# Cross attention's softmax denominators: column sums on TensorE in two pieces of 256 columns at every second step instead of four pieces of 128 at successive steps

## The chip, the cores and the metric

The program runs on one NeuronCore of a Trainium2 chip. The metric is the device time of one execution in microseconds (us); lower is better. The engines are named as in the profile: PE is TensorE (matmuls), PEld its weight loads, DVE is VectorE, ACT is ScalarE, POOL is GpSimd, SP is SyncE, whose queue issues the DMAs.

## What is computed

One decoder layer in fp32: self attention, cross attention to a context of 2048 tokens, and a small feed-forward part, each behind a layer norm. The change touches cross attention alone:

```python
def _L0_xattn_ref(q, k, v, w_q, w_k, w_v, w_o, mask):      # q: (2, 1024, 512); k = v = ctx: (2, 2048, 512)
    N_HEAD = 16
    D_K = D_MODEL // N_HEAD                                  # 32
    ...
    attn = jnp.einsum('bhqd,bhkd->bhqk', qh / temperature, kh)
    attn = jnp.where(mask[:, None, :, :] == 0, NEG, attn)
    attn = jax.nn.softmax(attn, axis=-1)
    out = jnp.einsum('bhqk,bhkd->bhqd', attn, vh)
    ...
    return out @ w_o.T
```

## The kernel before

`cross_attention` receives the projected queries, keys and values from memory and handles four heads at a time. Two batches times four groups of heads give 8 iterations (`it`), and the 1024 queries of an iteration are taken in two blocks of 512 (`f`). So there are 16 **query blocks**. A block walks over the 2048 keys in 16 **steps** `j` of 128 keys; over an iteration the steps are counted as `s` = 0 to 31. Tiles of this stage have names that begin with d_ in the trace.

The engines share a step like this. PE computes the scores of two steps ahead, `scores(s + 2)` (line 1450): for the four heads, whose operands lie in four groups of 32 partitions, three rounds of matmuls (high times high, low times high, high times low parts) into d_sc. Two heads share one pair slot d_sc of two banks, and there are three slots for two pairs a step. Then PE multiplies the exponentials of step s with the values, `values(s)` (line 1464, into d_ops), four heads side by side in groups of 32 output columns. Each fp32 matmul appears in the trace as two passes, so that a step's four are written "x8". ACT turns a pair slot into exponentials (line 1537, two activations of 128x1024 a step, d_p). DVE adds up the exponentials of 13 of the 16 steps' tiles with the first (line 1561 at j = 1, then line 1564, d_acc), and steps 6 and 11 (`on_pe`) are left out of these adds.

The softmax denominators, d_dps, come from matmuls with a block of ones (line 1472): they sum d_p of step 6, d_p of step 11 and d_acc over the 128 keys of a tile. Each of these three sources has 512 columns for each of four heads, and PE sums them in quarters of 128 columns, one quarter in a step: step 6's at steps 6 to 9, step 11's at steps 11 to 14, and d_acc's at steps 0 to 3 of the next block. After the last one DVE copies the sums out (`collect_sums`, d_den), SP sends them through memory into another shape and back, DVE inverts them (`invert`, d_fewi), SP spreads the inverse, and DVE multiplies it into the block's output (`quotient`, d_o, line 1582). These three stand in DVE's queue behind the adds of j = 3, 8 and 13 of the next block. At the end of a block DVE copies d_ops out (`collect`, line 1569), and the next block's `values` wait for that, since d_ops is a single buffer.

The order on each engine is the order in which the code is written; nothing is scheduled. Two waits tie PE and ACT together. An activation waits until its pair's scores are done. And a pair's scores wait in `slot_free` until the activation that read the same slot three pairs ago is done; the second pair of `scores(s + 2)` thus waits for the activation of the first pair of step s + 1:

```python
r = group(par, s, pair)
if r >= NS:
    pe.wait_ge(s_pr, exps_done(i, r - NS))
```

Of the kernel before, what the change touches and what calls it, by code (L numbers as in the profile page):

```python
# [26 lines left out]
JT = L // P  # L27
HALF = 512
# [39 lines left out]
def decoder_layer(nc, x, ctxT, mask, wqkv, wo_xwqT, bo, qk_scale, xwkvT, xwoT,  # L68
# [5 lines left out]
    with top:  # L74
# [40 lines left out]
        def project_outputs(o, w, tail):  # L115
            with ExitStack() as weights:
# [15 lines left out]
            ("ffn_wout", [P, D]), ("ffn_bout", [P, D]))]  # L132
        s_ffn = sem("ffn_loads")
        cross_attention(nc, sem, q2_dram, k2_dram, v2_dram, attn2T_dram, sum2_dram, rsum2_dram, ones, xwoT, wo_raw, xwo,
                        (norm2_q, norm2_k, mask_min, flags), (win, bin_, w1, b1, w2, b2, wout, bout), ffn_tiles, s_ffn)
        def rows(i, c):
# [1172 lines left out]
def cross_attention(nc, sem, q2_dram, k2_dram, v2_dram, attn2T_dram, sum2_dram, rsum2_dram, ones, xwoT, room, xwo,  # L1309
                    flag_data, ffn_drams, ffn_tiles, s_ffn):  # L1310

    with ExitStack() as ctx:
        def sb(name, shape, dt=F32):
            return ctx.enter_context(nc.sbuf_tensor(name, shape, dt))
# [5 lines left out]
        NP = 8  # L1320
        probs = [sb(f"d_p{i}", [P, 4 * HALF]) for i in range(NP)]
        acc = [sb(f"d_acc{f}", [P, 4 * HALF]) for f in range(NH)]
# [23 lines left out]
        ITS, STEPS = B * GROUPS, NH * JT  # L1346
        PAIR_STEPS = 2 * 2 * STEPS
        on_pe = [6, 11]
        QUARTER = HALF // 4
        on_dve = [j for j in range(1, JT) if j not in on_pe]  # L1350
        ADDS = len(on_dve)

        def group(par, s, pair):

            return 2 * STEPS * par + 2 * s + pair

        def exps_done(i, r):

            return NS + PAIR_STEPS * i + r + 1

        def added(it, f, j):

            return NP + NH * ADDS * it + ADDS * f + on_dve.index(max(j, 1)) + 1
# [63 lines left out]
        @block.tensor  # L1427
        def _(pe):
            pe.nop().then_inc(s_pv, NP)
            pe.nop().then_inc(s_pd, NH * len(on_pe))  # L1430

            def scores(i, par, s, nth=None, first=False):
                f, j = divmod(s, JT)
                if s == 0:
                    pe.wait_ge(s_kq[par], 64 * nth)
                def slot_free(pair):
# [3 lines that stand above are left out]
                    elif not first:  # L1440

                        pe.wait_ge(s_pr, exps_done(i - 1, max(q for q in range(PAIR_STEPS) if q % NS == r % NS)))

                for c, (k, q) in enumerate(((k_hi, q_hi), (k_hi, q_lo), (k_lo, q_hi))):
                    for h in range(4):
                        if c == 0 and h % 2 == 0:
                            slot_free(h // 2)
                        own = slice(h * DK, (h + 1) * DK)
                        slot = sc_ps[group(par, s, h // 2) % NS]
                        last = pe.matmul(slot[:, (h % 2) * HALF:(h % 2 + 1) * HALF], k[par][own, j * P:(j + 1) * P],  # L1450
                                         q[par][own, f * HALF:(f + 1) * HALF], start=(c == 0), stop=(c == 2))
                        if c == 2 and h % 2 == 1:
                            last.then_inc(s_sc, 1)

            def values(i, par, s, nth):
                it = 2 * i + par
                f, j = divmod(s, JT)
                if s == 0:
                    pe.wait_ge(s_v[par], 16 * nth)
                pe.wait_ge(s_pr, exps_done(i, group(par, s, 1)))  # L1460
                if j == 0:
                    pe.wait_ge(s_osb, NH * it + f + 2)
                for h in range(4):
                    last = pe.matmul(o_ps[32 * h:32 * h + 32, :], v_sb[par][:, j, 32 * h:32 * h + 32],  # L1464
                                     probs[s % NP][:, h * HALF:(h + 1) * HALF],
                                     start=(j == 0), stop=(j == JT - 1), skip_group_check=True)
                last.then_inc(s_pv, 1)

            def ones_quarter(source, k, start, stop):
                cols = slice(k * QUARTER, (k + 1) * QUARTER)  # L1470
                for h in range(4):
                    last = pe.matmul(den_ps[32 * h:32 * h + 32, cols], ones[:, 0:32],
                                     source[:, h * HALF + k * QUARTER:h * HALF + (k + 1) * QUARTER],
                                     start=start, stop=stop, skip_group_check=True)
                return last

            def probs_quarter(it, f, at):

                for first in on_pe:
                    k = at - first  # L1480
                    if 0 <= k < 4:
                        if at == on_pe[0]:
                            pe.wait_ge(s_dsb, NH * it + f + 2)
                        last = ones_quarter(probs[(JT * f + first) % NP], k, at == on_pe[0], False)
                        if k == 3:
                            last.then_inc(s_pd, 1)

            def sums_quarter(it, f, k):
                if k == 0:
                    pe.wait_ge(s_acc, added(it, f, on_dve[-1]))  # L1490
                last = ones_quarter(acc[f], k, False, k == 3)
                if k == 3:
                    last.then_inc(s_den, 1)

            def body(i, first, last):
                for par in range(2):
                    it = 2 * i + par
                    for s in range(STEPS):
                        if s + 2 < STEPS:
                            scores(i, par, s + 2)  # L1500
                        elif not (last and par == 1):
                            scores(i + par, 1 - par, s + 2 - STEPS, nth=i + 1 + par)
                        values(i, par, s, i + 1)
                        f, at = divmod(s, JT)
                        probs_quarter(it, f, at)
                        if at < 4 and f == 1:
                            sums_quarter(it, 0, at)
                        if at < 4 and f == 0 and not (first and par == 0):
                            sums_quarter(it - 1, 1, at)

            for s in range(2):
                scores(0, 0, s, nth=1, first=True)
            body(0, True, False)
            with pe.Fori(1, ITS // 2 - 1) as i:
                body(i, False, False)
            body(ITS // 2 - 1, False, True)
            for k in range(4):
                sums_quarter(ITS - 1, 1, k)

        @block.scalar  # L1520
        def _(act):
# [26 lines left out]
        def _(dve):  # L1548
# [22 lines left out]
            def collect_sums(it, f):  # L1571
                dve.wait_ge(s_den, NH * it + f + 1)
                dve.tensor_copy(den_sb[f][:], den_ps[:]).then_inc(s_dsb, 1)

            def invert(it, f):
                dve.wait_ge(s_few, 16 * (NH * it + f) + 16)
                dve.reciprocal(few_inverse[f][:], few_sums[f][:]).then_inc(s_inv, 1)

            def quotient(it, f):
                dve.wait_ge(s_rb, 64 * (NH * it + f) + 64)  # L1580
                dve.wait_ge(s_osb, NH * it + f + 3)
                dve.tensor_tensor(o_sb[f][:], o_sb[f][:], r_bc[f][:], ALU.mult).then_inc(s_quot, 1)

            def finish(it, f, j):
                if j == 3:
                    collect_sums(it, f)
                if j == 8:
                    invert(it, f)
                if j == 13:
                    quotient(it, f)  # L1590

            def body(i, first):
                for par in range(2):
                    it = 2 * i + par
                    for j in on_dve:
                        add(i, par, 0, j)
                        if not (first and par == 0):
                            finish(it - 1, 1, j)
                    collect(it, 0)
                    for j in on_dve:  # L1600
                        add(i, par, 1, j)
                        finish(it, 0, j)
                    collect(it, 1)
# [690 lines left out]
```

## Time and profile before

| what | us |
|---|---|
| three runs, median (lowest to highest) | 1904.29 (1901.24 to 1905.86) |
| the profiled execution, its own time | 1902.68 |
| its span in the trace | 1900.8 |
| PE busy | 1766.9 |
| DVE busy | 1278.9 |
| ACT busy | 1088.7 |

The span runs from the first to the last recorded instruction; the profiled execution lies 1.88 us above its span and 1.61 us below the median of the three runs. Cross attention takes the stretch from 1205 to 1757 us. Times in the trace's rows are starts in us from the span's start and durations in us; matmuls overlap, so that the distance between starts tells more than a duration.

### The profile page before, as it was taken

The page shows a single profiled execution, that of the slowest core. Times are in us where ns is not written, and L with a number is a line of the kernel's source. Part 1 is how long each engine was busy: PE and PEld are TensorE (multiplying, and loading weights), DVE is VectorE, ACT ScalarE, POOL GpSimd, SP SyncE. Part 2 cuts the span into 40 slices and gives each one's busy share as a digit, 9 for nine tenths or more (in the row PEclk, how much of TensorE's full clock was granted, in tenths as well). Part 3 has the DMA queues.
Part 4 walks back from the last instruction along what each step waited for, and adds up shares of the span by engine and source line. Part 5 has one row for each costly group of instructions (what it writes and reads, how often), then busy time and mean ns, then how long its engine had stood idle before and what let it go on. Part 6 is the DMA issues. An engine that isn't in the chain of part 4 may idle for free. (4 is left out here: it accounts for less than half of the span.)

```text
span 1900.8 us, 35265 instructions
## 1 busy us (share of the span) xinstructions
PE 1766.9 (93%) x13008; PEld 1079.6 (57%) x13008; DVE 1278.9 (67%) x1402; ACT 1088.7 (57%) x1368; POOL 156.4 (8%) x106
## 2 busy tenths in 40 slices
PE   6999689999999999999998988699999999999596
PEld 5888566666666666666655777244444444444463
DVE  5444246666666666666676553599999899999575
ACT  4444235555555555555563222599999899998232
POOL 0000111111111111111110210000000000000000
PEclk9999889999999999999999999799999999999797
DMA  6666300111111111111126532602022122200411
GB/s 232 200 204 200 115 12 22 57 41 62 44 61 45 61 45 61 45 61 45 62 90 194 187 124 89 238 13 102 20 107 107 41 81 107 107 18 21 162 63 48
DMA packets 102122, 170.85 MB, mean 90 GB/s; under 512 B 19692, under 2 KB 52972, under 8 KB 98920
## 3 DMA queue, kind: packets, MB, share of 16 engines
q1 hardware_dynamic: 101992, 169.12, 26.2%
q8 instruction: 81, 1.33, 0.3%
q14 instruction: 49, 0.40, 0.1%
HBM read 114.05 MB, written 55.03 MB: 89 GB/s over the span
## 5 line engine op out<-in xcount | busy, mean ns | idle before, releaser
L1537 ACT ACTIVATE d_p<-d_sc 128x1024 f32<-128x1024 f32 x512 | 495.4, 1023 | 65.8 <-PE d_sc L1450 63.8
L1564 DVE TENSOR_TENSOR d_acc<-d_acc,d_p 128x2048 f32<-128x2048 f32 x192 | 439.2, 2288 | 24.8 <-ACT d_p L1537 17.8
L513 ACT ACTIVATE probs<-sc_ps 128x1024 f32<-128x1024 f32 x256 | 248.2, 1022 | 103.4 <-PE sc_ps L415 97.9
L1464 PE MATMUL d_ops<-d_p,d_v 128*32 128x512 f32 x2048 | 274.8, 609 | 0.1
L426 PE MATMUL o_ps<-probs,qkv 128*64 128x512 f32 x1024 | 247.7, 605 | 0.0
L614 DVE TENSOR_TENSOR pacc<-pacc,probs 128x1024 f32<-128x1024 f32 x192 | 225.7, 1216 | 7.8 <-ACT probs L513 7.8
L578 DVE TENSOR_REDUCE ss<-sq 128x8 f32<-128x512 f32 x64 | 43.9, 686 | 251.0 <-ACT qkv L497 251.0
L388 PE MATMUL m_ps<-w_hi,xnT_hi 128*128 128x384 f32 x512 | 180.9, 353 | 21.0 <-PEq L823 12.6
L496 ACT ACTIVATE sq<-m_ps 128x256 f32<-128x256 f32 x128 | 49.2, 385 | 236.5 <-PE m_ps L390 236.5
L390 PE MATMUL m_ps<-w_hi,xnT_lo 128*128 128x384 f32 x512 | 174.2, 340 | 0.0
L389 PE MATMUL m_ps<-w_lo,xnT_hi 128*128 128x384 f32 x512 | 174.1, 340 | 0.0
L361 POOL TENSOR_TENSOR nrm<-ss,half 128x8 f32<-128x8 f32 x64 | 117.6, 1837 | 638.9 <-DVE ss L578 638.9
L1450 PE MATMUL d_sc<-d_qhi,d_khi 32*128 32x512 f32 x1024 | 141.8, 499 | 16.9 <-DMA d_qlo<-q_dram 12.4
L388 PEld LDWEIGHTS m_ps<-w_hi,xnT_hi 128*128 128x128 f32 x512 | 98.2, 192 | 64.2 <-issue 50.7
L426 PEld LDWEIGHTS o_ps<-probs,qkv 128*64 128x64 f32 x1024 | 62.2, 136 | 117.9 <-issue 117.6
L1450 PEld LDWEIGHTS d_sc<-d_qhi,d_khi 32*128 32x128 f32 x1024 | 59.1, 183 | 114.2 <-ACT d_p L1537 56.8
L415 PE MATMUL sc_ps<-qhi,khi 64*128 64x512 f32 x512 | 114.8, 445 | 0.4 <-ACT probs L513 0.4
L1450 PE MATMUL d_sc<-d_qlo,d_khi 32*128 32x512 f32 x1024 | 114.9, 396 | 0.0
L1450 PE MATMUL d_sc<-d_qhi,d_klo 32*128 32x512 f32 x1024 | 114.7, 395 | 0.0
L415 PE MATMUL sc_ps<-qlo,khi 64*128 64x512 f32 x512 | 101.0, 391 | 0.0
L415 PE MATMUL sc_ps<-qhi,klo 64*128 64x512 f32 x512 | 100.8, 390 | 0.0
L389 PEld LDWEIGHTS m_ps<-w_lo,xnT_hi 128*128 128x128 f32 x512 | 98.3, 192 | 0.0
(193 smaller groups left out, 2644.8 us busy)
## 6 DMA issues: line engine op xcount, KB each, us to landing
mask_sb<-mask SPq DMA_DIRECT2D x32, 512.0 KB, 3.9
wo_raw<-ctxT SPq DMA_DIRECT2D x9, 1024.0 KB, 6.4
k_dram<-c_khi SPq DMA_DIRECT2D x32, 256.0 KB, 2.7
k_dram<-c_klo SPq DMA_DIRECT2D x32, 256.0 KB, 2.9
v_dram<-c_wraw SPq DMA_DIRECT2D x32, 256.0 KB, 2.8
scaled<-rsum_dram SPq DMA_DIRECT2D x32, 256.0 KB, 3.8
attnT_dram<-scaled SPq DMA_DIRECT2D x16, 512.0 KB, 3.0
wo_raw<-attnT_dram SPq DMA_DIRECT2D x8, 1024.0 KB, 8.2
```

Source lines behind the costliest of these rows:

```text
L361: pool.tensor_tensor(nrm[:, k % 2, :], ss[:, k % 2, :], half8[:], ALU.pow).then_inc(s_nrm, 1)
L388: pe.matmul(m[:, 0:W3], xnT_hi[:, c, tok], w_hi[:, c, :], start=(c == 0), stop=False)
L389: pe.matmul(m[:, 0:W3], xnT_hi[:, c, tok], w_lo[:, c, :], start=False, stop=False)
L390: last = pe.matmul(m[:, 0:W3], xnT_lo[:, c, tok], w_hi[:, c, :], start=False, stop=(c == DC - 1))
L415: last = pe.matmul(sc_ps[f][:, h * HALF:(h + 1) * HALF], k_st[par][own, keys], q_st[par][own, q], start=(c == 0), stop=(c == 2))
L426: last = pe.matmul(o_ps[64 * h:64 * h + 64, q], qkv[par][:, j, 2 * P + 64 * h:2 * P + 64 * h + 64], probs[j % 2][f][:, h * HALF:(h + 1) * ...
L513: act.activation(probs[j % 2][f][:], sc_ps[f][:], ACT.Exp, scale=DH ** -0.5).then_inc(s_pr, 1)
L614: dve.tensor_tensor(acc[:], acc[:], probs[j % 2][f][:], ALU.add).then_inc(s_acc, 1)
L1450: last = pe.matmul(slot[:, (h % 2) * HALF:(h % 2 + 1) * HALF], k[par][own, j * P:(j + 1) * P], q[par][own, f * HALF:(f + 1) * HALF], start ...
L1464: last = pe.matmul(o_ps[32 * h:32 * h + 32, :], v_sb[par][:, j, 32 * h:32 * h + 32], probs[s % NP][:, h * HALF:(h + 1) * HALF], start=(j = ...
L1537: act.activation(probs[s % NP][:, pair * 2 * HALF:(pair + 1) * 2 * HALF], sc_ps[group(par, s, pair) % NS][:], ACT.Exp, scale=DK ** -0.5).t ...
L1564: dve.tensor_tensor(acc[f][:], acc[f][:], probs[s % NP][:], ALU.add).then_inc(s_acc, 1)
```

## The change

The two pieces of 256 columns of a source are issued at every second step: those of d_acc at steps 1 and 3 of the next block, those of step 6 at steps 7 and 9, those of step 11 at steps 11 and 13. DVE's three finishing operations stand one add later, behind j = 4, 9 and 14. The number of columns summed is the same.

```diff
         on_pe = [6, 11]
-        QUARTER = HALF // 4
+        SUMS_AT = (1, 3)
+        PROBS_AT = ((7, 9), (11, 13))
+        COLS = HALF // 2
...
-            def ones_quarter(source, k, start, stop):
-                cols = slice(k * QUARTER, (k + 1) * QUARTER)
+            def ones_half(source, k, start, stop):
+                cols = slice(k * COLS, (k + 1) * COLS)
                 for h in range(4):
                     last = pe.matmul(den_ps[32 * h:32 * h + 32, cols], ones[:, 0:32],
-                                     source[:, h * HALF + k * QUARTER:h * HALF + (k + 1) * QUARTER],
+                                     source[:, h * HALF + k * COLS:h * HALF + (k + 1) * COLS],
                                      start=start, stop=stop, skip_group_check=True)
                 return last
...
-            def probs_quarter(it, f, at):
-
-                for first in on_pe:
-                    k = at - first
-                    if 0 <= k < 4:
-                        if at == on_pe[0]:
+            def probs_half(it, f, at):
+
+                for i, (j, steps) in enumerate(zip(on_pe, PROBS_AT)):
+                    if at in steps:
+                        k = steps.index(at)
+                        if i == 0 and k == 0:
                             pe.wait_ge(s_dsb, NH * it + f + 2)
...
-                        probs_quarter(it, f, at)
-                        if at < 4 and f == 1:
-                            sums_quarter(it, 0, at)
-                        if at < 4 and f == 0 and not (first and par == 0):
-                            sums_quarter(it - 1, 1, at)
+                        probs_half(it, f, at)
+                        if at in SUMS_AT and f == 1:
+                            sums_half(it, 0, SUMS_AT.index(at))
+                        if at in SUMS_AT and f == 0 and not (first and par == 0):
+                            sums_half(it - 1, 1, SUMS_AT.index(at))
...
             def finish(it, f, j):
-                if j == 3:
+                if j == 4:
                     collect_sums(it, f)
-                if j == 8:
+                if j == 9:
                     invert(it, f)
-                if j == 13:
+                if j == 14:
                     quotient(it, f)
```

On PE, in the second query block of an iteration, this stood from the values of step 6 to those of step 9 before (names as in the trace; one row is four heads' matmuls, and the scores' three rounds are the rows on line 1450):

```order
L1464 MATMUL d_ops<-d_p,d_v 32x512 x4
L1472 MATMUL d_dps<-d_p,ones 32x128 x4
L1450 MATMUL d_sc<-d_qhi,d_khi 128x512 x4
L1450 MATMUL d_sc<-d_qlo,d_khi 128x512 x4
L1450 MATMUL d_sc<-d_qhi,d_klo 128x512 x4
L1464 MATMUL d_ops<-d_p,d_v 32x512 x4
L1472 MATMUL d_dps<-d_p,ones 32x128 x4
```

The same place of the changed kernel, whose lines are numbered two higher here:

```order
L1466 MATMUL d_ops<-d_p,d_v 32x512 x4
L1452 MATMUL d_sc<-d_qhi,d_khi 128x512 x4
L1452 MATMUL d_sc<-d_qlo,d_khi 128x512 x4
L1452 MATMUL d_sc<-d_qhi,d_klo 128x512 x4
L1466 MATMUL d_ops<-d_p,d_v 32x512 x4
L1474 MATMUL d_dps<-d_p,ones 32x256 x4
```

The piece behind the first values row is gone, and the one behind the second has twice the columns. Steps 6 and 8 hold no denominator matmuls now, steps 7 and 9 one piece each.

On DVE the finishing operations of a block stood in the next block's adds like this before:

```order
L1561 TENSOR_TENSOR d_acc<-d_p 128x2048
L1564 TENSOR_TENSOR d_acc<-d_acc,d_p 128x2048 x2
L1573 COPY d_den<-d_dps 128x512
L1564 TENSOR_TENSOR d_acc<-d_acc,d_p 128x2048 x4
L1577 RECIPROCAL d_fewi<-d_fews 128x16
L1564 TENSOR_TENSOR d_acc<-d_acc,d_p 128x2048 x4
L1582 TENSOR_TENSOR d_o<-d_o,d_rbc 128x512
L1564 TENSOR_TENSOR d_acc<-d_acc,d_p 128x2048 x2
L1569 COPY d_o<-d_ops 128x512
```

and like this in the changed kernel:

```order
L1563 TENSOR_TENSOR d_acc<-d_p 128x2048
L1566 TENSOR_TENSOR d_acc<-d_acc,d_p 128x2048 x3
L1575 COPY d_den<-d_dps 128x512
L1566 TENSOR_TENSOR d_acc<-d_acc,d_p 128x2048 x4
L1579 RECIPROCAL d_fewi<-d_fews 128x16
L1566 TENSOR_TENSOR d_acc<-d_acc,d_p 128x2048 x4
L1584 TENSOR_TENSOR d_o<-d_o,d_rbc 128x512
L1566 TENSOR_TENSOR d_acc<-d_acc,d_p 128x2048
L1571 COPY d_o<-d_ops 128x512
```

All three moved behind one more add; one add, instead of two, is left between the quotient and the copy of d_ops.

## Rows read from the trace of the kernel before

**Rows 1.** The page's head and its busy times by engine.
```profile
span 1900.8 us, 35265 instructions
PE 1766.9 (93%) x13008; PEld 1079.6 (57%) x13008; DVE 1278.9 (67%) x1402; ACT 1088.7 (57%) x1368; POOL 156.4 (8%) x106
```

**Rows 2.** Busy time by stretch: cross attention, and one query block of it.
```profile
core 0: us, PE busy (x) PEld busy (x) DVE busy (x) ACT busy (x) POOL busy (x), PEclk, DMA share, GB/s
1205.00:1757.00 552.00, 544.56 (x6648) 231.52 (x6652) 504.60 (x270) 497.18 (x513) 0.00 (x0) 0.99 0.21 75
1554.40:1587.90 33.50, 33.50 (x418) 14.22 (x417) 31.54 (x17) 30.94 (x33) 0.00 (x0) 1.00 0.16 50
```

**Rows 3.** Timeline of PE, steps 9 to 12 of that block.
```profile
start us, us, engine line op out<-in xcount [idle before <-releaser]
1573.17 1.06 PE L1464 MATMUL d_ops<-d_p,d_v 128*32 128x512 f32 x8
1574.05 0.40 PE L1472 MATMUL d_dps<-d_p,ones 128*32 128x128 f32 x8
1574.38 0.50 PE L1450 MATMUL d_sc<-d_qhi,d_khi 32*128 32x512 f32 x4
...
1575.28 1.07 PE L1464 MATMUL d_ops<-d_p,d_v 128*32 128x512 f32 x8
1576.28 0.68 PE L1450 MATMUL d_sc<-d_qhi,d_khi 32*128 32x512 f32 x4
...
1577.36 1.06 PE L1464 MATMUL d_ops<-d_p,d_v 128*32 128x512 f32 x8
1578.24 0.40 PE L1472 MATMUL d_dps<-d_p,ones 128*32 128x128 f32 x8
1578.57 0.51 PE L1450 MATMUL d_sc<-d_qhi,d_khi 32*128 32x512 f32 x4
...
1579.48 1.07 PE L1464 MATMUL d_ops<-d_p,d_v 128*32 128x512 f32 x8
```

**Rows 4.** Timeline of ACT, one activation beside them.
```profile
1575.38 1.02 ACT L1537 ACTIVATE d_p<-d_sc 128x1024 f32<-128x1024 f32 x1 [0.17 <-PE d_sc L1450]
```

**Rows 5.** Waits from 1250 to 1740 us: total us, times, longest.
```profile
engine line waited for: us in total, times, longest us
PEld d_sc L1450 <- ACT d_p L1537: 46.9, 181, 0.8
ACT d_p L1537 <- PE d_sc L1450: 42.1, 175, 2.1
DVE d_den L1573 <- PE d_dps L1472: 11.0, 15, 1.5
```

**Rows 6.** Timeline of PE, the values of steps 4, 5 and 6 of the block.
```profile
1562.85 1.06 PE L1464 MATMUL d_ops<-d_p,d_v 128*32 128x512 f32 x8
...
1564.91 1.06 PE L1464 MATMUL d_ops<-d_p,d_v 128*32 128x512 f32 x8
...
1566.83 1.06 PE L1464 MATMUL d_ops<-d_p,d_v 128*32 128x512 f32 x8
```

**Rows 7.** Timeline of PE, values of steps 3 to 6 of the first block.
```profile
1220.11 1.06 PE L1464 MATMUL d_ops<-d_p,d_v 128*32 128x512 f32 x8
...
1222.01 1.07 PE L1464 MATMUL d_ops<-d_p,d_v 128*32 128x512 f32 x8
...
1224.08 1.07 PE L1464 MATMUL d_ops<-d_p,d_v 128*32 128x512 f32 x8
...
1225.98 1.07 PE L1464 MATMUL d_ops<-d_p,d_v 128*32 128x512 f32 x8
```

**Rows 8.** Timeline of PE, the first values of the block and the next.
```profile
1554.38 0.64 PE L1464 MATMUL d_ops<-d_p,d_v 128*32 128x512 f32 x4
...
1587.90 0.64 PE L1464 MATMUL d_ops<-d_p,d_v 128*32 128x512 f32 x4
```

**Rows 9.** Timeline of DVE in the block.
```profile
1562.08 0.69 DVE L1573 COPY d_den<-d_dps 128x512 f32<-128x512 f32 x1 [0.66 <-PE d_dps L1472]
...
1577.44 4.62 DVE L1564 TENSOR_TENSOR d_acc<-d_acc,d_p 128x2048 f32<-128x2048 f32 x2 [0.84 <-ACT d_p L1537]
1581.98 0.68 DVE L1582 TENSOR_TENSOR d_o<-d_o,d_rbc 128x512 f32<-128x512 f32 x1
1582.58 4.61 DVE L1564 TENSOR_TENSOR d_acc<-d_acc,d_p 128x2048 f32<-128x2048 f32 x2
1587.11 0.68 DVE L1569 COPY d_o<-d_ops 128x512 f32<-128x512 f32 x1
```

**Rows 10.** Timeline of DVE behind the last block.
```profile
1746.13 4.62 DVE L1564 TENSOR_TENSOR d_acc<-d_acc,d_p 128x2048 f32<-128x2048 f32 x2 [0.87 <-ACT d_p L1537]
...
1758.60 3.35 DVE L1611 RECIPROCAL d_rbc<-d_dps 128x512 f32<-128x512 f32 x1
```

**Rows 11.** Timeline of PE behind the last block.
```profile
1755.93 1.86 PE L1472 MATMUL d_dps<-d_acc,ones 128*32 128x128 f32 x32 [2.43 <-DVE d_acc L1564]
```

More of the change, by code:

```diff
@@ L1467, in values, with sums_half @@
                 last.then_inc(s_pv, 1)
-            def ones_quarter(source, k, start, stop):
-                cols = slice(k * QUARTER, (k + 1) * QUARTER)
+            def ones_half(source, k, start, stop):
+                cols = slice(k * COLS, (k + 1) * COLS)
                 for h in range(4):
                     last = pe.matmul(den_ps[32 * h:32 * h + 32, cols], ones[:, 0:32],
-                                     source[:, h * HALF + k * QUARTER:h * HALF + (k + 1) * QUARTER],
+                                     source[:, h * HALF + k * COLS:h * HALF + (k + 1) * COLS],
                                      start=start, stop=stop, skip_group_check=True)
                 return last
-            def probs_quarter(it, f, at):
-                for first in on_pe:
-                    k = at - first
-                    if 0 <= k < 4:
-                        if at == on_pe[0]:
+            def probs_half(it, f, at):
[3 more added lines that the diff above has]
+                        if i == 0 and k == 0:
                             pe.wait_ge(s_dsb, NH * it + f + 2)
-                        last = ones_quarter(probs[(JT * f + first) % NP], k, at == on_pe[0], False)
-                        if k == 3:
+                        last = ones_half(probs[(JT * f + j) % NP], k, i == 0 and k == 0, False)
+                        if k == 1:
                             last.then_inc(s_pd, 1)
-            def sums_quarter(it, f, k):
+            def sums_half(it, f, k):
                 if k == 0:
                     pe.wait_ge(s_acc, added(it, f, on_dve[-1]))
-                last = ones_quarter(acc[f], k, False, k == 3)
-                if k == 3:
+                last = ones_half(acc[f], k, False, k == 1)
+                if k == 1:
                     last.then_inc(s_den, 1)
@@ L1516, in _ @@
             body(ITS // 2 - 1, False, True)
-            for k in range(4):
-                sums_quarter(ITS - 1, 1, k)
+            for k in range(2):
+                sums_half(ITS - 1, 1, k)
         @block.scalar
```

## The prediction

> **What bounds the kernel now.** The page's busy times come first: PE has work for 1766.9 of 1900.8 us [rows 1], but that is a mean over stages. The change lies in cross attention, so the table by stretch comes next. There, in one query block of 33.5 us, PE shows no idle time at all, DVE is busy 31.54 and ACT 30.94 [rows 2]. Three engines are near their limits, and a busy PE need not be an unhindered PE, so the order of PE's rows in time has to tell which wait ends last.
>
> I call a step with a denominator piece behind its values full, one without empty. PE's rows show what the steps cost [rows 3]. From values to the next scores takes 1.21 us in a full step (1573.17 to 1574.38; 1577.36 to 1578.57) and 1.00 in an empty one (1575.28 to 1576.28). From an unhindered scores row to the next values is 0.90 (1574.38 to 1575.28). So PE by itself needs 2.11 us for a full step and 1.90 for an empty one, and a quarter piece costs 0.21.
>
> The full step indeed takes 2.12 from values to values (1577.36 to 1579.48). The lone empty step takes 2.08 (1575.28 to 1577.36), not 1.90. Its first scores row lasts 0.68 instead of 0.50: the second pair of heads came 0.18 late. It waited for a free slot. The scores that began at 1574.38 let their first activation start at 1575.38, 1.00 later, after ACT had sat idle 0.17 for them; it took 1.02 [rows 4], up to 1576.40, and only then may the second pair of the next scores be written. From 1576.40 to the values at 1577.36 is another 0.96. The circle scores, activation, slot, scores thus sets 1.00 + 1.02 + 0.96 - 0.90 = 2.08 us as the least distance between values behind a step in which ACT waited for PE. The list of waits has both sides of it: PE's loads waited for the activations 181 times, and these for the scores 175 times [rows 5]. A full step (2.12) lies just above the circle, which costs it nothing; an empty one lies below and gains only 0.04.
>
> Where two empty steps stand together, the first takes 2.06 and the second 1.92 [rows 6]. The first block, which has no sums to take over, has empty steps in a row: 1.90, 2.07 and 1.90 follow each other [rows 7]. So a run of empty steps goes 2.07, 1.91, 2.07, ... With 12 full steps, and empty ones at 4 and 5 together, 10 and 15 alone, a block makes 12 x 2.12 + 2.07 + 1.91 + 2 x 2.07 = 33.56; the trace has 33.52 [rows 8]. The description holds.
>
> **The change part by part.** *The pieces.* Twelve quarter pieces a block become six of twice the columns. No row before has a 256-column piece. From below: if all of the 0.21 were a fixed cost, a half piece would cost 0.21. From above: values, two passes of 512 columns with the change over to scores, take 1.00, and half of that is 0.50. I take twice a quarter, 0.42, because the columns seem to be all that is paid: from values to the ones behind them is 0.88 for 512 columns (1573.17 to 1574.05), a quarter of which is 0.22, and a quarter piece costs 0.21. PE then saves nothing: 6 x 0.42 is 12 x 0.21.
>
> On this the Trainium skill speaks otherwise: TensorEngine Tiling (Array Packing), section Instruction Overhead, says that each matmul has about 60 cycles of overhead on TRN2. By that, 25 ns at 2.4 GHz would go with each of the two passes of the six pieces that vanish, 0.30 us a block, and the sum below would come to about 1912. The rows above, 0.22 against 0.21, leave no room for it.
>
> *The steps.* A step with a half piece costs 2.12 + 0.21 = 2.33. It lies 0.25 above the circle, so nothing waits in it and nothing is gained by ACT meanwhile, since ACT is waiting for scores. The empty steps are now 0, 2, 4, 5, 6, 8, 10, 12, 14 and 15. That is two runs of three (14, 15 and the next block's 0; 4, 5, 6) and four lone ones. Each run begins behind a step in which ACT waited, so its first step costs 2.07. Per block: 6 x 2.33 + 2 x (2.07 + 1.91 + 2.07) + 4 x 2.07 = 13.98 + 12.10 + 8.28 = 34.36. Against 33.56 this is **0.80 us more**: the piece that is taken out of a step is hardly paid back (0.05), and the step that gets it pays in full (0.21).
>
> The first block had no sums at steps 0 to 3; its steps 6 to 15 go from 4 x 2.12 + 2.07 + 4 x 2.12 + 2.07 = 21.10 to 2.07 + 2.33 + 2.07 + 2.33 + 2.07 + 2.33 + 2.07 + 2.33 + 2.07 + 1.91 = 21.58, 0.48 more. At the end of the last block PE waits for DVE's last add [rows 11], and DVE runs without a gap from its add of step 12 on [rows 10]. So only steps 0 to 9 count there: 21.58 against 20.94, 0.64 more. The four pieces at the very end, two now, lie beside DVE's own last work, whose reciprocal starts at 1758.60, after they have ended; they cost nothing.
>
> *DVE's order.* The copy of the sums waited 0.66 for PE in this block [rows 9] and 11.0 in 15 times [rows 5]. One add later it will not wait: the second half piece is issued in step 3 (some 8 us into the block) and four adds end past 9. That gains nothing, since DVE waits for the exponentials of step 12 anyway (0.84) [rows 9]. The DMAs between copy, inverse and quotient keep the distance of four adds that they had. If they were late, DVE would wait with an add behind it. PE's wait for the copied sums moves from step 6 to step 7, five steps behind the copy. PE's wait for the last add moves from step 0 to step 1, when that add is over.
>
> *The end of a block.* The next values wait for DVE's copy of d_ops. The add of step 12 starts at 1577.44, 2.16 after step 10's values; from there to the end of the copy (1587.79) DVE has no gap; the values follow at 1587.90 [rows 8, 9]: 12.62 in all. PE's steps 10 to 15 now make 2.07 + 2.33 + 2.07 + 2.33 + 2.07 + 1.91 = 12.78. DVE's side, whose work is the same in another order, stays hidden by 0.16.
>
> **The sum.** 14 x 0.80 + 0.48 + 0.64 = 12.3 us, as much as 15.4 full blocks. The profiled execution would take 1902.68 + 12.3 = 1915.0; against the median, 1.61 higher, 1916.6.
>
> **The rivals.** *Slack evens the steps out (faster).* If the activations ran far enough ahead during a long step, all ten empty steps would take 1.91: 6 x 2.33 + 10 x 1.91 = 33.08, 0.48 less a block, 1897. For it speaks that second empty steps do take 1.91. Against it: the circle starts with the scores just computed, and with three slots no activation can be older. It decides for faster only if a lone empty step behind a 2.33 step falls below 1.95; every lone one now takes 2.06 to 2.08 (step 10: 2.08).
>
> *A fixed cost goes.* If half of the quarter's 0.21 were fixed, a half piece would cost 0.32, a block 33.76, and the time 1907, within what can't be told from no change (0.3%, 5.7 us); at 0.29 before and after are equal. The proportion 0.22 to 0.21 speaks against it. The rule named above is the mild form of this.
>
> *DVE decides at the block's end (slower yet).* The quotient is now one add nearer to the copy of d_ops. If the inverse comes late and the whole 0.68 of the quotient shows, less the 0.16 of cover, each of 14 blocks loses 0.52, and the time is 1924. Against it: DVE has one add more before it as well.
>
> **How the numbers follow.** The forecast gets 73 in 100, the fixed cost 12 (half of them within 0.3%), DVE at the block's end 9, even steps 6. The bounds of the half piece, 0.21 and 0.50, give 34.36 - 1.26 and 34.36 + 0.48 a block: 1897 and 1924. The upper part of this and DVE's rival stay in the range to 1922; on the lower side the mild fixed cost is in it and the evened steps are left out: 1909 to 1922. Slower by over 0.3% 0.88, within 0.07, faster 0.05.
>
> **What would show it.** In the changed trace, denominator rows of 256 columns at every second step; values to scores 1.42 there and 1.00 elsewhere; values to values 2.33, and 2.07 in lone empty steps; 34.3 us a block; longer idle times of ACT before the scores that come behind a half piece, and DVE's wait for the sums gone. I am wrong if a half piece takes clearly less than 0.42, if lone empty steps fall to 1.9, or if the values of step 0 wait for the copy of d_ops.

## The result, and the profile after

The changed kernel takes 1916.59 us in the median of 6 runs (1907.21 to 1921.89), the kernel before 1903.95 in 6 runs beside them. The ratio is 1.0074 with a 95% interval of 1.0044 to 1.0104: slower, by 8 to 20 us. (The ratio is estimated from all the runs and need not be the quotient of the two medians, which is 1.0066 here.) These lines are from the page of the changed kernel's profiled execution, its totals and two of its costliest groups:

```profile
span 1905.3 us, 33729 instructions
PE 1775.1 (93%) x12240; PEld 1068.3 (56%) x12240; DVE 1279.0 (67%) x1402; ACT 1086.3 (57%) x1368; POOL 158.2 (8%) x106
L1539 ACT ACTIVATE d_p<-d_sc 128x1024 f32<-128x1024 f32 x512 | 492.8, 1023 | 78.8 <-PE d_sc L1452 73.1
L1566 DVE TENSOR_TENSOR d_acc<-d_acc,d_p 128x2048 f32<-128x2048 f32 x192 | 439.3, 2288 | 45.9 <-ACT d_p L1539 40.0
```

PE has 768 matmuls fewer than in [rows 1], half of the denominator matmuls, and is busy 8.2 us longer. ACT, with the same work, waited 73.1 us for scores, against 63.8 on the page of the kernel before:

```profile
L1537 ACT ACTIVATE d_p<-d_sc 128x1024 f32<-128x1024 f32 x512 | 495.4, 1023 | 65.8 <-PE d_sc L1450 63.8
```

This execution (1907.21) was the fastest of the six, and only 4.5 us over that of before, so the stage has to be looked at by itself. The list of cross attention's score matmuls gives the first and the last start; first the kernel before:

```profile
L1450 PE MATMUL d_sc<-d_qhi,d_khi x1024: 467/493/792, 1205.4 to 1749.4; 32*128 32x512 f32 x171
```

and the changed one:

```profile
L1452 PE MATMUL d_sc<-d_qhi,d_khi x1024: 488/494/792, 1202.1 to 1756.4; 32*128 32x512 f32 x171
```

544.0 us became 554.3. The stage is 10.3 us longer; the work ahead of it happened to take 3.3 us less in this execution and the work behind it (1900.8 - 1749.4 before, 1905.3 - 1756.4 after) 2.5 less. Nothing in the change reaches the work ahead. Behind the last scores it reaches only the end of the last block, which took no longer: DVE's last reciprocal starts 9.2 us behind the last scores before and 9.1 after, by the trace's lists of both tiles. So below the stage's length is compared beside the whole time.

This is what PE's timeline shows in the changed kernel, from the values of step 13 of a query block to those of step 3 of the next, which answers to [rows 3]:

```profile
start us, us, engine line op out<-in xcount [idle before <-releaser]
1585.04 1.07 PE L1466 MATMUL d_ops<-d_p,d_v 128*32 128x512 f32 x8
1585.92 0.61 PE L1474 MATMUL d_dps<-d_p,ones 128*32 128x256 f32 x8
1586.47 0.50 PE L1452 MATMUL d_sc<-d_qhi,d_khi 32*128 32x512 f32 x4
...
1587.37 1.07 PE L1466 MATMUL d_ops<-d_p,d_v 128*32 128x512 f32 x8
1588.36 0.68 PE L1452 MATMUL d_sc<-d_qhi,d_khi 32*128 32x512 f32 x4
...
1589.44 1.06 PE L1466 MATMUL d_ops<-d_p,d_v 128*32 128x512 f32 x8
...
1591.42 1.06 PE L1466 MATMUL d_ops<-d_p,d_v 128*32 128x512 f32 x8
...
1593.41 1.07 PE L1466 MATMUL d_ops<-d_p,d_v 128*32 128x512 f32 x8
1594.29 0.61 PE L1474 MATMUL d_dps<-d_acc,ones 128*32 128x256 f32 x8
1594.84 0.51 PE L1452 MATMUL d_sc<-d_qhi,d_khi 32*128 32x512 f32 x4
...
1595.74 1.06 PE L1466 MATMUL d_ops<-d_p,d_v 128*32 128x512 f32 x8
...
1597.81 1.07 PE L1466 MATMUL d_ops<-d_p,d_v 128*32 128x512 f32 x8
```

From values to scores is 1.43 us with a half piece between them (1585.04 to 1586.47, 1593.41 to 1594.84). The step with it takes 2.33 (1585.04 to 1587.37, 1593.41 to 1595.74), the lone empty step 2.07 (1595.74 to 1597.81), the run of three 2.07, 1.98 and 1.99 (1587.37 to 1593.41). In an empty step the first scores row again lasts 0.68, as its second pair of heads waits for a slot. On ACT, the activation that follows a half piece came after a longer idle time than that of [rows 4]:

```profile
1587.47 1.03 ACT L1539 ACTIVATE d_p<-d_sc 128x1024 f32<-128x1024 f32 x1 [0.56 <-PE d_sc L1452]
```

A block takes 34.37 us now, 33.55 before. This is measured from its first scores to the next block's, as the median over eleven blocks: the first, the last and the three in which the engines' loops begin anew are left out.

### The profile page after: what moved, and what is told of

Read it like the earlier page. It is cut to its first block and busy times, and to the rows that moved or that the text cites. A ratio compares the mean times of both kernels' runs of the same rounds, so it can differ in the third digit from the quotient of the medians.

```text
span 1905.3 us, 33729 instructions
## 1 busy us (share of the span) xinstructions
PE 1775.1 (93%) x12240; PEld 1068.3 (56%) x12240; DVE 1279.0 (67%) x1402; ACT 1086.3 (57%) x1368; POOL 158.2 (8%) x106
## 5 line engine op out<-in xcount | busy, mean ns | idle before, releaser
L1539 ACT ACTIVATE d_p<-d_sc 128x1024 f32<-128x1024 f32 x512 | 492.8, 1023 | 78.8 <-PE d_sc L1452 73.1
L1452 PEld LDWEIGHTS d_sc<-d_qhi,d_khi 32*128 32x128 f32 x1024 | 71.5, 183 | 192.6 <-issue 110.4
L1452 PE MATMUL d_sc<-d_qhi,d_khi 32*128 32x512 f32 x1024 | 154.4, 499 | 16.1 <-DMA d_qlo<-q_dram 12.6
L1452 PE MATMUL d_sc<-d_qhi,d_klo 32*128 32x512 f32 x1024 | 127.0, 394 | 0.0
L1452 PE MATMUL d_sc<-d_qlo,d_khi 32*128 32x512 f32 x1024 | 126.9, 395 | 0.0
```

The source lines that it names most:

```text
L1539: act.activation(probs[s % NP][:, pair * 2 * HALF:(pair + 1) * 2 * HALF], sc_ps[group(par, s, pair) % NS][:], ACT.Exp, scale=DK ** -0.5).t ...
```

## Experiments

The table has for each kernel the whole time beside runs of the kernel before on the same chip, the length of cross attention (first to last scores row) and that of a block (the median over eleven, as above). The kernel before differs by up to 4.6 us from row to row, so a time is compared with the one beside it. Each row has one trace.

| kernel | median us (runs) | kernel before, us | ratio, 95% interval | stage us | block us |
|---|---|---|---|---|---|
| before | | | | 544.0 | 33.55 |
| changed | 1916.59 (6) | 1903.95 | 1.0074 [1.0044, 1.0104] | 554.3 | 34.37 |
| quarters, DVE later | 1906.31 (10) | 1901.55 | 1.0025 [0.9999, 1.0051] | 544.0 | 33.53 |
| halves, bunched | 1904.96 (10) | 1901.55 | 1.0031 [1.0005, 1.0057] | 548.2 | 33.87 |
| quarters, short activations | 1902.23 (1) | 1901.55 | none | 537.5 | 33.08 |
| halves, short activations | 1897.13 (1) | 1901.55 | none | 534.4 | 33.01 |
| fifths | 1899.39 (12) | 1901.57 | 0.9972 [0.9954, 0.9990] | 540.2 | 33.32 |
| thirds | 1904.31 (10) | 1901.57 | 1.0010 [0.9987, 1.0032] | 547.3 | 33.76 |
| fifths, quotient early | 1896.23 (12) | 1906.15 | 0.9957 [0.9938, 0.9975] | 539.6 | 33.20 |
| changed, again | 1917.29 (6) | 1906.15 | 1.0061 [1.0037, 1.0085] | 554.2 | 34.36 |

The theory is the forecast's: a half piece costs twice a quarter, its step pays this in full, and the steps emptied give back almost nothing, because the circle scores, activation, slot, scores keeps a lone empty step at 2.07. The main rival is that a piece of 256 columns is itself dearer than two of 128; the other, that DVE's new order costs. That ACT or PE is simply short of time is excluded by an estimate of their own work in a block of the changed kernel: ACT's 32 activations at 1.023 us make 32.7, and PE's steps without any wait, 6 x 2.33 + 10 x 1.90, make 33.0, both well below 34.37.

**DVE's part of the change alone.** To the kernel before:

```diff
-                if j == 3:
+                if j == 4:
                     collect_sums(it, f)
-                if j == 8:
+                if j == 9:
                     invert(it, f)
-                if j == 13:
+                if j == 14:
                     quotient(it, f)
```

> The quarters of before with DVE's three finishing operations one add later, as in the change; nothing else. The forecast's theory (the steps pay): DVE's order costs nothing, 33.5 us a query block and 1904 us, as before. Rival (the move of the quotient towards the copy of d_ops costs at the block's end): up to 0.5 us a block more, 34.0, and about 1911 us.

The stage is 544.0 us long and the block 33.53, against 544.0 and 33.55 before. DVE's order costs nothing. The whole time lies 0.25% higher with an interval that reaches below 1; in the stage there is nothing of it, and what else moved in those runs is not known.

**Half pieces at neighbouring steps.** To the changed kernel:

```diff
-        SUMS_AT = (1, 3)
-        PROBS_AT = ((7, 9), (11, 13))
+        SUMS_AT = (1, 2)
+        PROBS_AT = ((7, 8), (11, 12))
```

> Half pieces at neighbouring steps, 1 and 2, 7 and 8, 11 and 12, so that the empty steps stand together: 13 to 15 with 0, 3 to 6, 9 and 10. Still six pieces of 256 columns. Theory (an empty step pays back little only where it follows a step in which ACT waited): 6 x 2.33 + two runs of 2.07 + 1.91 + 2.07 + 1.91 + one of 2.07 + 1.91 = 33.9 us a block, up to 34.0 if DVE's copy at the block's end shows, about 1910 us. Rival (a piece of 256 columns is itself dearer than two of 128): six pieces cost what they do in the changed kernel, 34.4 us a block, 1916 us.

The block takes 33.87 us: the same six pieces with the same columns, 0.50 less than in the changed kernel. A dearer piece would cost as much here, so that rival can't be the whole. The whole time was expected at about 1910 and came to 1904.96, beside 1901.55 of the kernel before; the stage is 4.2 us longer than before. PE's timeline of this kernel, the values of steps 6 to 11 of a block:

```profile
1570.69 1.07 PE L1466 MATMUL d_ops<-d_p,d_v 128*32 128x512 f32 x8
...
1572.59 1.06 PE L1466 MATMUL d_ops<-d_p,d_v 128*32 128x512 f32 x8
...
1574.92 1.06 PE L1466 MATMUL d_ops<-d_p,d_v 128*32 128x512 f32 x8
...
1577.25 1.06 PE L1466 MATMUL d_ops<-d_p,d_v 128*32 128x512 f32 x8
...
1579.32 1.06 PE L1466 MATMUL d_ops<-d_p,d_v 128*32 128x512 f32 x8
...
1581.23 1.07 PE L1466 MATMUL d_ops<-d_p,d_v 128*32 128x512 f32 x8
```

Step 6, the last empty one of a run of four, takes 1.90; steps 7 and 8, with the half pieces, 2.33 each; the empty steps 9 and 10 take 2.07 and 1.91. The pieces cost what they did, and of the empty steps in a row every other one now goes at 1.9.

**Shorter activations, with quarters and with halves.** Both kernels get

```diff
+        SHORT = 2 * HALF - 256
...
-                    act.activation(probs[s % NP][:, pair * 2 * HALF:(pair + 1) * 2 * HALF],
-                                   sc_ps[group(par, s, pair) % NS][:], ACT.Exp, scale=DK ** -0.5).then_inc(s_pr, 1)
+                    n = 2 * HALF if isinstance(i, int) and par == 0 and s < NP else SHORT
+                    act.activation(probs[s % NP][:, pair * 2 * HALF:pair * 2 * HALF + n],
+                                   sc_ps[group(par, s, pair) % NS][:, 0:n], ACT.Exp, scale=DK ** -0.5).then_inc(s_pr, 1)
```

with the first of the four iterations of ACT's loop written out ahead of it (not shown). Behind the first 8 tiles both leave out a quarter of the exponentials, so they serve to find the cause and are no candidates. Each ran once.

> Quarters as before, but each activation of cross attention turns only 768 of its 1024 columns (the first 8 tiles excepted), so that a quarter of the exponentials is left out (the old ones stay in the tile) and the activation takes 0.81 instead of 1.02 us. Theory: the circle scores, activation, slot, scores falls from 2.08 to 1.87 us, below PE's own 1.90 for an empty step; empty steps take 1.90, 12 x 2.12 + 4 x 1.90 = 33.0 us a block. Rival (dearer pieces): the block falls by less than 0.3 us or by the same amount as with half pieces.

> The changed kernel with the same short activations (a quarter of the exponentials is left out). Theory: lone empty steps now take 1.90 and pay back what the full ones cost: 6 x 2.33 + 10 x 1.90 = 33.0 us a block, no more than with quarters and short activations. Rival (dearer pieces): the 0.8 us a block between half pieces and quarters stay, about 33.8 us a block.

33.08 us a block with quarters, 33.01 with halves: the 0.82 between the two kernels is gone, without a change to any matmul. The mean activation of the second is 816 ns (1023 before), by its groups of instructions:

```profile
L1541 ACT ACTIVATE d_p<-d_sc 128x768 f32<-128x768 f32 (+1 forms) x512 | 391.1, 816 | 160.2 <-PE d_sc L1453 159.5 <-DVE d_acc L1572 0.4
```

and PE's timeline of the values of steps 7 to 11 there shows what came back:

```profile
1570.27 1.07 PE L1467 MATMUL d_ops<-d_p,d_v 128*32 128x512 f32 x8
...
1572.59 1.07 PE L1467 MATMUL d_ops<-d_p,d_v 128*32 128x512 f32 x8
...
1574.49 1.07 PE L1467 MATMUL d_ops<-d_p,d_v 128*32 128x512 f32 x8
...
1576.81 1.07 PE L1467 MATMUL d_ops<-d_p,d_v 128*32 128x512 f32 x8
...
1578.71 1.07 PE L1467 MATMUL d_ops<-d_p,d_v 128*32 128x512 f32 x8
```

A step with a half piece still takes 2.32 (1570.27 to 1572.59, 1574.49 to 1576.81); the lone empty step behind it now takes 1.90. The pieces cost what they did; the wait for the activation is what had swallowed the return. That is the theory's circle, shown by taking a part of it away. The 33.01 us are PE's own 33.0 of the sum above: with the shorter circle hardly anything but PE's work is left. ACT waits longer for scores than in the changed kernel, 159.5 us against 73.1, and the stage is shorter.

**Thirds.** The three sources in pieces of 176, 168 and 168 columns, at steps 0 to 2, 6 to 8 and 11 to 13, DVE as before. To the changed kernel, whose helpers now take the columns from these lists (not shown, nor are DVE's three conditions):

```diff
-        SUMS_AT = (1, 3)
-        PROBS_AT = ((7, 9), (11, 13))
-        COLS = HALF // 2
+        SUMS_AT = (0, 1, 2)
+        SUMS_COLS = (0, 176, 344, 512)
+        PROBS_AT = ((6, 7, 8), (11, 12, 13))
+        PROBS_COLS = ((0, 176, 344, 512), (0, 176, 344, 512))
```

> Between quarters and halves: each source in three pieces of 176, 168 and 168 columns, at steps 0 to 2, 6 to 8 and 11 to 13, DVE's order that of before. Theory: 9 steps of 1.90 + 0.29 = 2.19 and empty steps 3 to 5, 9 and 10, 14 and 15: 19.7 + 6.05 + 2 x 3.98 = 33.7 us a block, about 1907 us. Rival (fewer pieces are cheaper or dearer in proportion to their number): three pieces fewer than before would move the block half as far as six fewer did, to 33.95.

The block takes 33.76, nearer to the theory's 33.7 than to 33.95, and the time can't be told from that of before (1.0010).

**Fifths.** The other way, pieces just small enough for the circle. To the changed kernel, with the same helpers as the thirds:

```diff
-        SUMS_AT = (1, 3)
-        PROBS_AT = ((7, 9), (11, 13))
-        COLS = HALF // 2
+        SUMS_AT = (0, 1, 2, 3)
+        SUMS_COLS = (0, 128, 256, 384, 512)
+        PROBS_AT = ((6, 7, 8, 9, 10), (11, 12, 13, 14, 15))
+        PROBS_COLS = ((0, 104, 208, 312, 412, 512), (0, 104, 208, 312, 412, 512))
...
-                if j == 4:
+                if j == 3:
                     collect_sums(it, f)
-                if j == 9:
+                if j == 8:
                     invert(it, f)
-                if j == 14:
+                if j == 13:
                     quotient(it, f)
```

> The other way: the sums of steps 6 and 11 in five pieces of 104 or 100 columns, at steps 6 to 10 and 11 to 15; d_acc's quarters stay at steps 0 to 3, and DVE's order is that of before. Only steps 4 and 5 are empty. Theory: a step with a fifth needs 1.90 + 0.17 = 2.07 us of PE and goes at the circle's 2.08, so the ten steps 6 to 15 take 20.8 us instead of 8 x 2.12 + 2 x 2.07 = 21.1; 33.2 us a block, some 4 us less than before, about 1900 us, unless DVE's copy of d_ops at the block's end (12.62 us behind step 10's values, against 6 x 2.08 = 12.48 of PE) holds a block to 33.4. Rival (each piece has a fixed cost): two pieces more a block, no gain or a loss, 33.6 us a block.

More pieces, and faster: 33.32 a block, 0.9972. The steps with a fifth go at 2.07 to 2.08, as the circle allows. The last step does not. DVE's timeline of this kernel at a block's end, and PE's values of step 15 and of the next step 0:

```profile
1571.75 4.62 DVE L1567 TENSOR_TENSOR d_acc<-d_acc,d_p 128x2048 f32<-128x2048 f32 x2 [0.66 <-ACT d_p L1540]
1576.28 0.69 DVE L1585 TENSOR_TENSOR d_o<-d_o,d_rbc 128x512 f32<-128x512 f32 x1
1576.89 4.61 DVE L1567 TENSOR_TENSOR d_acc<-d_acc,d_p 128x2048 f32<-128x2048 f32 x2
1581.41 0.68 DVE L1572 COPY d_o<-d_ops 128x512 f32<-128x512 f32 x1
```

```profile
1579.97 1.07 PE L1467 MATMUL d_ops<-d_p,d_v 128*32 128x512 f32 x8
...
1582.15 1.06 PE L1467 MATMUL d_ops<-d_p,d_v 128*32 128x512 f32 x8
```

The copy of d_ops ended at 1582.09 behind a DVE without a gap, and the values followed at once: 2.18 instead of 2.08. Where PE's steps are even, DVE's chain shows.

**Fifths with an earlier quotient**, so that it lies in DVE's 0.66 us of waiting. To the fifths:

```diff
-                if j == 8:
+                if j == 5:
                     invert(it, f)
-                if j == 13:
+                if j == 10:
                     quotient(it, f)
```

> The fifths again, with DVE's inverse behind the add of j = 5 instead of 8 and the quotient behind j = 10 instead of 13, into the 0.69 us that DVE waits there. Theory (with the steps evened out, DVE's chain from the add of step 12 to the copy of d_ops ends last at the block's end): this chain is shorter by the quotient's 0.6 us, the last step falls from 2.20 to the circle's 2.08, 33.2 us a block, 2 us less than the fifths, some 4 to 6 us less than before. Rival (something else of the block's end sets the 2.20): the block stays at 33.31.

The block falls to 33.20 and the time to 0.9957 [0.9938, 0.9975] of the kernel before, 5 to 12 us less. That it is better than the fifths shows in the block alone, since the intervals of the two ratios overlap. DVE now reaches the copy before PE's values are there, by its timeline:

```profile
1571.49 0.69 DVE L1585 TENSOR_TENSOR d_o<-d_o,d_rbc 128x512 f32<-128x512 f32 x1
1572.25 9.27 DVE L1567 TENSOR_TENSOR d_acc<-d_acc,d_p 128x2048 f32<-128x2048 f32 x4
1581.72 0.69 DVE L1572 COPY d_o<-d_ops 128x512 f32<-128x512 f32 x1 [0.20 <-PE d_ops L1467]
```

This version beats the kernel before, and with 1896.23 beside 1917.29 the changed one too.

**The changed kernel again**, unaltered:

> The changed kernel once more, unaltered, on the chip of the run beside it, to see how far its whole time and its cross attention part agree: 34.4 us a block and 1916 us by the forecast; if the stage alone counts, 10 to 12 us over the kernel before.

554.2 us of stage and 34.36 a block, as in the first trace (554.3, 34.37), and 1.0061. In both traces the eleven blocks take 34.35 to 34.39. The stage as a whole repeats to 0.1 us by luck in part: the first block took 36.1 us in one trace and 37.2 in the other, and the block at the middle loop start 38.6 and 37.4, which happens to cancel.

## Why the prediction was right, point by point

*The cost of a half piece* was bounded between 0.21 and 0.50 and taken as 0.42; the rows give 0.43 (1.43 less 1.00). No fixed cost fell away with the six pieces. The Trainium skill's about 60 cycles for each matmul (TensorEngine Tiling (Array Packing), Instruction Overhead) were read as a cost added to every matmul, which would have made the block 0.30 us shorter, an estimate from that figure. The section's next line, by which one column has the same latency as 60, makes them a least time for short matmuls, and read so they say nothing against twice a quarter at 128 and 256 columns. The trace agrees with that: 0.43 against 2 x 0.21.

*The steps.* Forecast 2.33, 2.07 and 34.36 a block; measured 2.33, 2.07 and 34.37. That the circle holds the lone empty steps is shown by the short activations, and that the empty steps in a row give back more by the bunched pieces.

*DVE's order* was costed at nothing; that is what it costs when it is moved alone. DVE's wait for the sums is gone, as forecast: the copy begins without one.

```profile
1600.63 0.68 DVE L1575 COPY d_den<-d_dps 128x512 f32<-128x512 f32 x1
```

One detail was misread: step 7 is not five steps behind this copy. Its piece begins at 1607.08, 5.8 us after the copy's end or less than three steps, which was still enough.

*The end of a block* was argued with a detail that does not hold. The values of step 0 were to be clear of DVE's copy by 0.16 us, and it was named as a sign of error if they waited for it. They did wait, a little, by DVE's timeline of the changed kernel:

```profile
1588.19 2.29 DVE L1566 TENSOR_TENSOR d_acc<-d_acc,d_p 128x2048 f32<-128x2048 f32 x1
1590.67 0.69 DVE L1571 COPY d_o<-d_ops 128x512 f32<-128x512 f32 x1 [0.19 <-PE d_ops L1466]
```

The copy ended at 1591.36 and the values of step 0 began at 1591.42. DVE was not late: it stood idle 0.19 us for the values of step 15. The wait is PE's own values, the copy, and PE again (1.06 + 0.17 + 0.69 + 0.06 = 1.98 us from values to values), a path that the prediction had not listed. It made the middle step of that run 1.98 instead of 1.91, and the next step, 1.99 instead of 2.07, gave it back: the three take 6.04 against the 6.05 of the sum.

*The sum* was 12.3 us; the stage grew by 10.3 in one trace and 10.2 in the other, and the whole time by 12.6 and 11.1 in the medians (1916.59 against 1903.95; 1917.29 against 1906.15). The eleven blocks are right: they grew by 0.80 and 0.79 us in the mean of the two traces, where 0.80 was forecast. The term that was mis-sized is that of the three blocks in which the engines' loops begin anew. They grew by 0.4 to 0.6 in the first trace and by 0.45, -0.6 and 0.4 in the second, not by 0.80 each: 1.4 and 0.3 us where the sum has 2.4. Just ahead of the first of them, in the kernel before, PE's timeline has

```profile
1341.56 1.07 PE L1464 MATMUL d_ops<-d_p,d_v 128*32 128x512 f32 x8
1342.44 0.40 PE L1472 MATMUL d_dps<-d_p,ones 128*32 128x128 f32 x8
1342.83 0.49 PE L1450 MATMUL d_sc<-d_qhi,d_khi 32*128 32x512 f32 x2
1343.66 0.49 PE L1450 MATMUL d_sc<-d_qhi,d_khi 32*128 32x512 f32 x2 [0.33 <-ACT d_p L1537]
...
1344.55 1.07 PE L1464 MATMUL d_ops<-d_p,d_v 128*32 128x512 f32 x8
```

This is a step 13, of 2.99 us. The second pair of its scores starts 0.83 behind the first (1342.83 to 1343.66), and PE sits idle for an activation for 0.33 of it. In the changed kernel step 13 holds a half piece, and PE's timeline has at the same place

```profile
1339.88 1.07 PE L1466 MATMUL d_ops<-d_p,d_v 128*32 128x512 f32 x8
...
1342.70 1.06 PE L1466 MATMUL d_ops<-d_p,d_v 128*32 128x512 f32 x8
```

which is 2.82 us. At all three places step 13 took 2.99 before and 2.81 to 2.83 in both traces of the changed kernel, while elsewhere it went from 2.12 to 2.33. So the wait there covers the larger piece; the sum did not count it. What keeps ACT at these places is not known. The -0.6 comes mostly from step 0 of the middle one, which took 3.3 us before and 3.1 and 2.0 in the two traces after; its cause is open too. And the first block, from its first scores to the next block's, took 36.5 us before and 36.1 and 37.2 in the two traces of the changed kernel, so that its forecast 0.48 can't be told. That the median of the whole time met the forecast to 0.1 us is more than the argument earned: the stage is about 2 us short of it.

*The rivals.* Slack that evens the steps out did not exist: lone empty steps stayed at 2.07, and went to 1.90 only with a shorter activation. A fixed cost that goes was excluded by the 0.43. DVE at the block's end did not decide here, but it did as soon as the fifths made PE's steps even, at 0.12 us a block.

## What to carry to other kernels

The steps of this kernel suggest a way of working. Where two engines pass a few buffers to and fro, find the time around the circle and compare each step of the busy engine with it. Work that is added to a step below the circle is free up to it, and work that is taken out below it is not returned: spread side work so that every step comes out just at the circle, and if it must be uneven, put the light steps next to each other. An engine that shows as busy all the time, as PE here, may be waiting inside its instructions; the distances between the starts of equal rows tell it, the busy share doesn't.

## What the runs showed of the hardware that was not expected

Waiting inside a group of matmuls does not appear as idle time of PE: in the block of [rows 2] PE is busy 33.50 of 33.50 us, while the scores of its lone empty step 10 came 0.18 us late [rows 3]. And equal blocks repeat very closely (34.35 to 34.39 us over both traces of the changed kernel; 33.55 and 33.53 in two kernels that differ in DVE's order alone), while the time ahead of the stage varied from 1202.1 to 1214.4 us over the ten traces, though no kernel here changes anything in it.
